# One-core attention and feed-forward block in FP32: masking moves from TensorE into VectorE's row maximum, FFN weight preparation moves to ScalarE, the first rotation's sum moves to VectorE, and the orders of all engines change

**Profiler page.** How to read it: one execution, slowest core, us unless ns; L and a number is a source line. 1 busy time by engine, 2 the same in 40 slices (tenths; PEclk the granted TensorE clock), 3 DMA queues, 4 the chain that set the end, 5 groups by cost and what they waited for, 6 DMA issues and landing times.

```text
span 289.1 us, 5187 instructions
## 1 busy us (share of the span) xinstructions
PE 267.8 (93%) x1531; PEld 211.5 (73%) x1531; DVE 231.7 (80%) x582; ACT 228.7 (79%) x390; POOL 166.3 (58%) x254
## 2 busy tenths in 40 slices
PE   8698799999999999999999999999999998999660
PEld 4577598897677868786888678867876777897430
DVE  2579979999987998789869896799799359254983
ACT  3366547637689778897899999689999989998992
POOL 3333215413343397376793988758829987899123
PEclk9969899999999999999999999999999999999995
DMA  7852462438639934573777237913693320202205
GB/s 183 144 75 59 127 78 48 87 78 189 177 76 238 171 56 94 133 175 75 119 172 177 69 77 200 224 24 82 174 224 88 84 72 1 73 2 73 73 3 145
DMA packets 58011, 31.94 MB, mean 110 GB/s; under 512 B 33408, under 2 KB 54400, under 8 KB 57984
## 3 DMA queue, kind: packets, MB, share of 16 engines
q1 hardware_dynamic: 57024, 30.76, 47.3%
q10 hardware_dynamic: 960, 0.85, 1.2%
HBM read 9.18 MB, written 4.19 MB: 46 GB/s over the span
## 4 chain that ended last, share of the span: by engine, by line
PE 83%; ACT 6%; DVE 5%; issue 4%; POOL 1%; ACTq 0%; POOLq 0%; DVEq 0%
PE pair L565 17%; PE bank L584 17%; PE bank L610 5%; PE bank L651 5%; PE bank L659 5%; PE bank L660 5%; PE bank L598 4%; PE pair L628 4%; PE pair L629 4%; ACT res L1051 3%; PE pair L668 2%; PE pair L641 2%; PE bank L617 2%; PE pair L643 2%; PE pair L642 2%
## 5 line engine op out<-in xcount | busy, mean ns | idle before, releaser
L378 POOL TENSOR_TENSOR hid_lo<-hid,hid_hi 128x1024 fp32r<-128x1024 f32 x28 | 66.4, 2389 | 27.8 <-ACT hid_hi L1024 27.8
L976 ACT ACTIVATE prob<-pair,negmax 128x128 f32<-128x128 f32 (+3 forms) x64 | 47.3, 742 | 18.8 <-DVE negmax L1430 15.1
L1430 DVE TENSOR_REDUCE negmax<-pair 128x1 f32<-128x128 f32 (+3 forms) x64 | 46.9, 748 | 12.0 <-PE pair L568 11.9
L584 PE MATMUL bank<-probT,xa 128*128 128x512 f32 (+3 forms) x160 | 54.7, 485 | 0.0
L584 PEld LDWEIGHTS bank<-probT,xa 128*128 128x128 f32 x160 | 28.9, 191 | 20.0 <-issue 15.6
L565 PE MATMUL pair<-qkT_hi 128*128 128x512 f32 (+3 forms) x96 | 39.5, 411 | 0.8 <-ACT tok L991 0.5
L1440 DVE STREAM_TRANSPOSE turned<-prob 128x128 f32<-128x128 f32 (+7 forms) x56 | 39.5, 725 | 0.6 <-ACT prob L976 0.6
L343 POOL TENSOR_TENSOR tok<-rot_cos,rot_sin 128x512 f32<-128x512 f32 x16 | 20.7, 1293 | 28.5 <-ACT tok L991 28.5
L565 PE MATMUL pair<-qkT_lo,qkT_hi 128*128 128x512 f32 (+3 forms) x96 | 33.3, 347 | 0.0
L565 PE MATMUL pair<-qkT_hi,qkT_lo 128*128 128x512 f32 (+3 forms) x96 | 33.3, 347 | 0.0
L1017 ACT ACTIVATE hid<-pair,b_sb,alpha 128x1024 f32<-128x1024 f32 x28 | 32.9, 1208 | 0.1
(11 more groups left out here) (117 smaller groups left out, 657.1 us busy)
## 6 DMA issues: line engine op xcount, KB each, us to landing
probT<-turned SPq DMA_DIRECT2D x96, 116.0 KB, 2.3
probT<-turned SPq DMA_DIRECT2D x128, 52.0 KB, 1.9
xq<-in_L_attn_x_dram SPq DMA_DIRECT2D x28, 128.0 KB, 3.7
xa<-in_L_attn_x_dram SPq DMA_DIRECT2D x7, 512.0 KB, 4.6
out_dram<-res SPq DMA_DIRECT2D x7, 512.0 KB, 3.2
hid<-in_L_ffn_w_dram SPq DMA_DIRECT2D x2, 256.0 KB, 3.2
out_dram<-res SPq DMA_DIRECT2D x2, 256.0 KB, 2.3
xa<-in_L_attn_x_dram SPq DMA_DIRECT2D x1, 256.0 KB, 3.6
```

The lines of the kernel that those rows point to most:

```text
L378: pool.tensor_tensor(hid_lo[:, j, :], hid[:, j, :], hid_hi[:, j, :].bitcast(F32), ALU.subtract).then_inc(s_hid_lo[j], 1)
L584: ins = pe.matmul(bank_of["px", g, c][:, 0:n * P], xa[c % 2][:, j, :], probT[g][:, :, TG * j:TG * j + n, :].rearrange("p n m i -> p m n i" ...
L976: act.activation(prob[r % 3][:, 0:(r + 1) * P], pair_of["score", r, c][:, slice(*columns(r))], ACT.Exp, bias=negmax[:, r:r + 1], accum_out ...
L1430: dve.tensor_reduce(negmax[:, r:r + 1], pair_of["score", r, c][:, slice(*columns(r))], axis=AX.X, op=ALU.max, negate=True).then_inc(s_max[ ...
```

**Old kernel.**

| what | value |
|---|---|
| time before, median of 3 runs (range) | 291.37 us (289.44 to 291.97) |
| the profiled execution: its time, its span | 290.87 us, 289.1 us |
| busy of the span: PE, PEld, DVE, ACT, POOL | 93%, 73%, 80%, 79%, 58% |
| mean granted TensorE clock | 0.971 |
| chain of waits: PE, ACT, DVE, issue, POOL | 83%, 6%, 5%, 4%, 1% |
| 10 to 20 us: PE, DVE, ACT busy, granted clock | 6.83, 6.74, 6.38 us, 0.66 |
| 20 to 30 us: PE, DVE, ACT busy, granted clock | 9.24, 9.68, 6.28 us, 1.00 |
| 30 to 40 us: PE, DVE, ACT busy, granted clock | 7.89, 8.81, 4.78 us, 0.83 |
| 60 to 80 us: PE, DVE, ACT busy, granted clock | 19.96, 19.76, 10.96 us, 1.00 |
| 110 to 140 us: PE, DVE, ACT busy, granted clock | 30.00, 26.17, 25.14 us, 1.00 |
| the copy of 128x1024 into tok on ScalarE, x16 | 1,025 ns each |
| the sum into tok on GpSimd, x16 | 1,293 ns each |
| VectorE's large steps of the FFN weights | 1.51 + 1.66 + 0.68 + 0.68 + 0.68 + 0.67 + 0.66 us |

**Task.**

```python
B, T, D, H = 8, 1024, 128, 512            # sequences, tokens, features, hidden width

def binarize(w):                          # value: mean |w| of the row, times sign(w)
    return jnp.mean(jnp.abs(w), axis=1, keepdims=True) * jnp.sign(w)

def attention(x, wq, wk, wv, wo):
    q, k, v = x @ wq[0], x @ wk[0], x @ wv[0]
    q, k = rope(q), rope(k)               # first 64 columns rotated, last 64 as they are
    s = (q * D**-0.5) @ (k * D**-0.5).T
    s = s - 1e30 * (i < j)                # causal mask
    return softmax(s) @ v @ wo

def rope(x):
    rot, skip = jnp.split(x, 2, axis=-1)
    even, odd = jnp.split(rot, 2, axis=-1)
    return jnp.concatenate([even * cos - odd * sin, even * sin + odd * cos, skip], -1)

x = layernorm(x + attention(x, wq, wk, wv, wo))
h = gelu(x @ binarize(w1).T + b1)
x = layernorm(x + h @ binarize(w2).T + b2)
```

**Modification.**

- The matmul that added the mask is gone. GpSimd prepares one row of 1,024 mask values, zero but for its last 128 columns. VectorE's row maximum becomes one tensor_tensor_reduce: it adds the end of the mask row to the scores, multiplies by -1, writes that back over the scores in PSUM, and keeps the minimum, which is the negated maximum. The exponential reads the negated scores with scale -1.
- The signs, the mean magnitudes and the copies of the turned signs of the FFN weights are made by ScalarE instead of VectorE.
- ScalarE's copy into tok takes only the 64 columns of each 128 that are not rotated. GpSimd's sum no longer waits for that copy; TensorE's turning of q and k waits for both.
- In the first sequence VectorE makes the two sums of the rotation; GpSimd makes them from the second sequence on.
- Three more warming matmuls stand ahead of the first turning of q and k, TensorE waits for 2 instead of 7 constants at the start, and the lists of SyncE, GpSimd, TensorE, ScalarE and VectorE have new orders throughout. The numbers of steps are otherwise unchanged.

The diff, cut to the steps that change and to the first lines of the new orders:

```diff
@@ -60,8 +60,7 @@
 
 
         ident = sb("ident", [P, P])
-        ident_bf = sb("ident_bf", [P, P], BF16)
-        mask_bf = sb("mask_bf", [P, P], BF16)
+        mask_row = sb("mask_row", [P, T], BF16)
         minus_half = sb("minus_half", [P, NT])
         cos_sb = sb("cos_sb", [P, NT, ROT])
         sin_sb = sb("sin_sb", [P, NT, ROT])
@@ -116,8 +113,7 @@
         ln2 = sb("ln2", [P, LN_STEPS, NT])
 
 
-        neg1 = hid[:, 0, 0:H].rearrange("p (f d) -> p f d", d=D)
-        neg2 = hid[:, 0, H:2 * H]
+        magnitude = hid[:, 0, 0:2 * H].rearrange("p (w h) -> p w h", w=2)
         sgn1 = hid[:, 1, 0:H].rearrange("p (f d) -> p f d", d=D)
         sgn2 = hid[:, 1, H:2 * H]
         w1_sb = hid[:, 2, 0:H].rearrange("p (f d) -> p f d", d=D)
@@ -295,14 +292,15 @@
         def _(pool):
 
             pool.memset(ident[:, :], 0.0).then_inc(s_const, 1)
-            pool.memset(ident_bf[:, :], 0.0).then_inc(s_const, 1)
-            pool.memset(mask_bf[:, :], 0.0).then_inc(s_const, 1)
+            pool.wait_ge(s_const, 1)
+            pool.affine_select(out=ident[:, :], in_=ident[:, :], compare_op=ALU.not_equal, fill=1.0,
+                               base=0, pattern=[[-1, P]], channel_multiplier=1).then_inc(s_const, 1)
+            pool.memset(mask_row[:, :], 0.0).then_inc(s_const, 1)
             pool.memset(minus_half[:, :], -0.5).then_inc(s_const, 1)
             pool.wait_ge(s_const, 4)
-            for m in (ident, ident_bf):
-                pool.affine_select(out=m[:, :], in_=m[:, :], compare_op=ALU.not_equal, fill=1.0,
-                                   base=0, pattern=[[-1, P]], channel_multiplier=1).then_inc(s_const, 1)
-            pool.affine_select(out=mask_bf[:, :], in_=mask_bf[:, :], compare_op=ALU.is_ge, fill=MASKED,
+
+            diagonal = mask_row[:, T - P:T]
+            pool.affine_select(out=diagonal, in_=diagonal, compare_op=ALU.is_ge, fill=MASKED,
                                base=0, pattern=[[-1, P]], channel_multiplier=1).then_inc(s_const, 1)
 
             for g, rows in enumerate(GROUPS):
@@ -338,7 +336,9 @@
                                    ALU.subtract).then_inc(s_xT_lo[h], 1)
 
             def rotation_sum(h, c):
-                pool.wait_ge(s_tok[h], c + 1)
+                pool.wait_ge(s_rot_mul[h], c + 1)
+                if c > 0:
+                    pool.wait_ge(s_qkT[2 * h + 1], c)
                 four = tok[:, TG * h:TG * (h + 1), :].rearrange("p n (j d) -> p n j d", d=D)
                 pool.tensor_tensor(four[:, :, :, 0:ROT], rot_cos[:, h, :, :, :], rot_sin[:, h, :, :, :],
                                    ALU.add).then_inc(s_rot_add[h], 1)
...
@@ -471,7 +469,7 @@
 
             pe.wait_ge(s_warm, 1)
             keep_warm(8)
-            pe.wait_ge(s_const, 7)
+            pe.wait_ge(s_const, 2)
 
             def wait_freed(task, i, c):
 
@@ -536,19 +534,19 @@
                 pe.matmul(bank_of["wvo", 0, 0][:, P:P + D], wvT, wo_sb, start=True, stop=True).then_inc(s_prep_pe, 1)
 
             def setup_turn_sgn1():
-                pe.wait_ge(s_prep, 3)
+                pe.wait_ge(s_signs, 1)
                 dst = next_bank("sgn", 0, 0)
                 for f in range(NF):
                     ins = pe.transpose(dst[:, f * P:(f + 1) * P], sgn1[:, f, :], ident[:, :])
-                ins.then_inc(s_prep_pe, 1)
+                ins.then_inc(s_signs_pe, 1)
 
             def setup_turn_sgn2():
-                pe.wait_ge(s_prep, 4)
+                pe.wait_ge(s_signs, 2)
                 dst = next_bank("sgn", 1, 0)
                 blocks = sgn2.rearrange("d (p f) -> d f p", f=NF)
                 for f in range(NF):
                     ins = pe.transpose(dst[:, f * P:(f + 1) * P], blocks[:, f, :], ident[:, :])
-                ins.then_inc(s_prep_pe, 1)
+                ins.then_inc(s_signs_pe, 1)
 
             def scores(r, c):
                 for n in (0, 1) if r < TG else (2, 3):
@@ -560,12 +558,9 @@
                 for lo, hi in ((first, min(last, BANK)), (BANK, last)):
                     if lo >= hi:
                         continue
-                    diagonal = hi == last
                     for n, (qp, kp) in enumerate(parts):
                         ins = pe.matmul(dst[:, lo:hi], qp[:, 0, me], kp[:, 1, lo - first:hi - first],
-                                        start=n == 0, stop=n == 2 and not diagonal)
-                    if diagonal:
-                        ins = pe.matmul(dst[:, hi - P:hi], ident_bf[:, :], mask_bf[:, :], start=False, stop=True)
+                                        start=n == 0, stop=n == 2)
                 ins.then_inc(s_score[r], 1)
 
             def weigh_group(g, first, last, c):
@@ -646,6 +641,7 @@
             def turn_qk(n, c):
 
                 pe.wait_ge(s_rot_add[n // 2], c + 1)
+                pe.wait_ge(s_tok[n // 2], c + 1)
                 dst = next_bank("qkT", n, c)
                 for t in range(TG):
                     ins = pe.transpose(dst[:, t * P:(t + 1) * P],
@@ -702,188 +698,189 @@
             keep_warm(4)
             project(0, 0)
             project(1, 0)
+            keep_warm(3)
             turn_qk(0, 0)
             turn_qk(1, 0)
             turn_qk(2, 0)
             scores(0, 0)
+            setup_turn_wv()
             scores(1, 0)
             scores(2, 0)
-            setup_turn_wv()
             scores(3, 0)
+            setup_wvo()
             turn_qk(3, 0)
-            setup_wvo()
             project(0, 1)
+            setup_turn_sgn1()
             project(1, 1)
+            setup_turn_sgn2()
             scores(4, 0)
             scores(5, 0)
+            turn_qk(0, 1)
             scores(6, 0)
+            scores(7, 0)
             turn_row(4, 0)
-            scores(7, 0)
-            setup_turn_sgn1()
...
@@ -974,7 +971,28 @@
                     else:
                         act.wait_ge(s_turned[last[0]], by_squares(*last))
                 act.activation(prob[r % 3][:, 0:(r + 1) * P], pair_of["score", r, c][:, slice(*columns(r))], ACT.Exp,
-                               bias=negmax[:, r:r + 1], accum_out=rowsum[:, r:r + 1]).then_inc(s_exp[r], 1)
+                               scale=-1.0, bias=negmax[:, r:r + 1], accum_out=rowsum[:, r:r + 1]).then_inc(s_exp[r], 1)
+
+            def setup_signs():
+                act.wait_ge(s_ffn_in, 16 * 4)
+                act.activation(sgn1, w1_sb, ACT.Sign).then_inc(s_signs, 1)
+                act.activation(sgn2, w2_sb, ACT.Sign).then_inc(s_signs, 1)
+
+            def setup_magnitudes():
+
+                act.wait_ge(s_ffn_in, 16 * 4)
+                for f in range(NF):
+                    act.activation(magnitude[:, 0, f * D:(f + 1) * D], w1_sb[:, f, :], ACT.Abs, scale=1.0 / D,
+                                   accum_out=alpha1[:, f:f + 1])
+                act.activation(magnitude[:, 1, :], w2_sb, ACT.Abs, scale=1.0 / H, accum_out=alpha2[:, 0:1]).then_inc(s_sums, 1)
+
+            def setup_weights():
+                act.wait_ge(s_signs_pe, 1)
+                act.activation(sgn1T[:, :, :].rearrange("p f m -> p (f m)"), bank_of["sgn", 0, 0][:, :], ACT.Copy)
+                act.wait_ge(s_signs_pe, 2)
+                act.wait_ge(s_sums, 2)
+                act.activation(sgn2T[:, :, :].rearrange("p f m -> p (f m)"), bank_of["sgn", 1, 0][:, :], ACT.Copy
+                               ).then_inc(s_weights, 1)
 
             def xT_high(h, c):
                 act.wait_ge(s_xT[h], c + 1)
@@ -988,7 +1006,8 @@
                 act.wait_ge(s_rot_mul[h], c + 1)
                 if c > 0:
                     act.wait_ge(s_qkT[2 * h + 1], c)
-                act.activation(tok[:, TG * h:TG * (h + 1), :].rearrange("p n c -> p (n c)"), pair_of["qk", h, c][:, :],
+                act.activation(tok[:, TG * h:TG * (h + 1), :].rearrange("p n (j d) -> p n j d", d=D)[:, :, :, ROT:D],
+                               pair_of["qk", h, c][:, :].rearrange("p (n j d) -> p n j d", j=2, d=D)[:, :, :, ROT:D],
                                ACT.Copy).then_inc(s_tok[h], 1)
 
             def pxT_copy(h, c):
@@ -1068,299 +1087,302 @@
             xT_high(0, 0)
             xT_high(1, 0)
             tok_copy(0, 0)
+            qkT_high(0, 0)
             tok_copy(1, 0)
-            qkT_high(0, 0)
             qkT_high(1, 0)
+            setup_signs()
+            qkT_high(2, 0)
             xT_high(0, 1)
-            qkT_high(2, 0)
+            exponentials(0, 0)
             xT_high(1, 1)
-            exponentials(0, 0)
             exponentials(1, 0)
             exponentials(2, 0)
+            exponentials(3, 0)
             qkT_high(3, 0)
-            exponentials(3, 0)
+            setup_magnitudes()
             tok_copy(0, 1)
+            setup_weights()
             tok_copy(1, 1)
             exponentials(4, 0)
+            exponentials(5, 0)
             xT_high(0, 2)
-            exponentials(5, 0)
+            exponentials(6, 0)
+            qkT_high(0, 1)
+            qkT_high(1, 1)
+            exponentials(7, 0)
```

(174 more changed lines are left out.)

841 lines of the change are left out of this document (389 added, 452 removed).

**Estimate beforehand.** The prediction had TensorE busy nearly throughout from about 40 to 260 us, with 83% of the chain of waits, and VectorE filling 88% of the steady stages. Sum: 291.4 - 3.2 - 1.5 - 2.5 = 284.2 us, between 279 and 290.

**Effect.** New time over old: 0.9597, so faster.

| | before | after |
|---|---|---|
| median of 4 runs (range) | 291.67 us (289.44 to 293.01) | 279.88 us (279.05 to 279.98) |
| ratio, 95% interval | | 0.9597 (0.9534 to 0.9660) |
| profiled execution: its time, its span | 290.87 us, 289.1 us | 279.05 us, 277.3 us |
| busy: PE, DVE, ACT | 267.8, 231.7, 228.7 us | 258.5, 228.6, 225.1 us |
| mean granted clock | 0.971 | 0.986 |

What follows compares the result with a forecast made beforehand.

Steps and rivals of the forecast that it cites:

- the new orders counted as nothing: Whole kernel: the new orders of the engines' lists, like the tail, were given no gain or loss in the sum.
- the mask matmul is worth 3.2 us in the saturated stretches: Steady stages, TensorE: 64 mask matmuls at about 0.07 us make 4.5 us; some 45 in saturated stretches save 3.2 us.
- VectorE pays 0.01 us a row, 0.5 us in all, for the fused maximum: Steady stages, VectorE: fused add, minimum and write-back priced from 677 and 685 ns rows; even 0.1 us a row makes 6.4 us.
- the strongest rival: Row maximum from 40 us on: fusing costs 0.3 us more, VectorE gains 19 us, about 295 us; slower by over 1%: 0.10.
- 1.5 us off the chain of the first rotation: Start: a VectorE sum of some 0.68 us replaces ScalarE's 1.03 us copy and GpSimd's 1.28 us sum, saving about 1.5 us.
- 2.5 us for weight preparation off VectorE: Start: VectorE, full there, loses at least 6.5 us of weight preparation to ScalarE; 2.5 us of it counted as gain.

**Why the forecast of a faster kernel held, and why its sum was too small.**

The forecast was 284.2 us from 291.4 us, a gain of 7.2 us. The kernel took 279.88 us against 291.67 us (ratio 0.9597, 0.9534 to 0.9660), a gain of 11.8 us. The direction held, and the time fell 0.9 us inside the favourable edge of the range of 279 to 290 us. The width of that range carried it, not the sum: the measured gain is 1.6 times the forecast one, and the sum's idea of parts that add up failed.

**The main cause.** The gain is not a sum of separate parts. It comes from new steps and new orders together. The new steps in the old orders took 287.2 us (ratio 0.9838). The old steps in the new orders took 299.3 us (ratio 1.0300), slower than the kernel before. Only both give 0.9597. In the profiled executions the start-up, up to the first output projection (the product with wvo), took 45.3 us before; the steps alone saved 4.8 us of it, the orders alone lost 7.0 us, and together they saved 6.8 us. From there to the end it took 243.8 us before, 243.9 us with the steps alone, 244.4 us with the orders alone, and 238.8 us with both: 5.0 us that neither half gives. One limit stands: with the orders alone, the places of VectorE's FFN weight steps had to be chosen, so how much slower than before that kernel is depends on this choice.

The parts taken out of the changed kernel one at a time show the same. The old orders cost 7.3 us, the mask matmul 5.5 us, the old first rotation 5.0 us and the weight steps on VectorE 9.8 us, by the medians: 27.6 us in all, out of a gain of 11.8 us.

**Step: the new orders counted as nothing.** This step failed. Taking them away cost 2.4%, about 7 us: 2.0 us in the start-up and 5.1 us from the first output projection to the end (243.9 against 238.8 us). With the new steps in the old orders the time freed on TensorE was not used: TensorE's share of the chain of waits fell from 83% to 44%, and VectorE (22%) and the issue of the DMAs that carry the turned squares (15%) took its place.

**Step: the mask matmul is worth 3.2 us in the saturated stretches.** The price of one was read rightly, 0.07 us from the gap in the chain and not the listed 235 ns. With the matmul put back into the changed kernel, the time rose to 285.4 us, and the stretch from the first to the last output projection grew by 4.3 us, 0.07 us for each of 64. That it stood as a term of its own was wrong: the same replacement alone in the kernel before gave 289.6 us, ratio 0.9971 (0.9920 to 1.0021), nothing clear of the noise.

**Step: VectorE pays 0.01 us a row, 0.5 us in all, for the fused maximum.** Nearly right, though the sum left the 0.5 us out. The instruction takes 758 ns on average against 748 for the plain one. An accumulator read of 138 ns follows each, which had not been foreseen, but the next instruction can start together with it: VectorE was busy 1.2 us longer with the fused maximum than with the plain one in the changed kernel (228.6 against 227.4 us), and 1.0 us longer in the kernel before (232.7 against 231.7 us). So the slower outcome named as the strongest rival, 295 us with VectorE as the limit, did not come; that figure was not worked out from rows either, as VectorE's 231.7 us and 19 us more are 251 us of busy time.

**Step: 1.5 us off the chain of the first rotation.** The durations were right: TensorE's first turning began at 11.15 us and not at 12.64 us. What was missed is the clock. Before, TensorE waited 2.5 us for copy and sum, and its granted clock then fell to 0.50 until almost 20 us, so that the first scores ran at half rate. After, it is 1.00 from the start to past 40 us. With the copy and GpSimd's sum put back for the first sequence, the clock fell to 0.50 from about 14 to 21 us, the first projection came 3.0 us later, and the median was 284.9 us (ratio 0.9718, wide interval of 0.9638 to 0.9798). Three more warming matmuls are not what keeps the clock: without them the kernel took 279.5 us, with the clock at 1.00. The table of the profile had shown the clock of 0.66 and 0.83; the sum had no term for it.

**Step: 2.5 us for weight preparation off VectorE.** Too small. With those steps back on VectorE the kernel took 289.7 us (ratio 0.9947), about 10 us more. A sign step that takes 0.69 us alone took 1.76 us over a GpSimd instruction (0.62 us on ScalarE), the sign steps held up a row maximum, TensorE stood still for 4.8 us, and the clock fell to 0.50 until about 38 us. In its profiled execution 7.8 us of the loss are in the start-up; the other 3.4 us lie between the first and the last output projection, where TensorE waited 2.0 us for a load of input tokens at 178.4 us and the clock fell again. How much of this belongs to the work and how much to the place that was chosen for it in the list stays open.

**What stays open.** Which of the many moves in the orders carries the gain behind the start-up was not tried. The stretch from the last output projection to the end grew from 26.4 to 28.9 us; two feed-forward steps with 8 matmuls moved into it (TensorE is busy there for 16.5 us and not for 13.5 us), so part of that is moved work, and the rest was not looked into.

**What to carry to other kernels.**

Price parts of a change together when they touch engines that wait for one another: here the steps alone gave 1.6%, the orders alone cost 3%, and both gave 4%. Read the granted clock of the start-up beside the busy shares; a wait of TensorE that a change shortens can be worth its own length and the half-rate stretch behind it. When a kernel is cut into stages at an instruction, check that the same work lies on each side of the cut in both kernels. Price a matmul by the gap that it leaves in the chain (0.07 us here), not by its listed duration (235 ns), and look for a second instruction behind any reduction that is fused with an elementwise step.

**What the runs showed of the hardware that was not expected.**

- The fused add, scale and minimum ran almost as fast as the plain maximum (692 against 677 ns at 512 columns) though it also reads a bf16 operand and writes PSUM. The accumulator read behind it is listed at 138 ns, but the next instruction can start together with it, and VectorE was busy only 1.0 to 1.2 us longer for 64 rows.
- Three warming matmuls before a wait changed nothing: with them and a wait of 2.57 us the clock still fell to 0.50, and without them and with a wait of 1.01 us it stayed at 1.00 (279.5 us against 279.9 us).
- In the middle of a dense stream a wait of 2.02 us for a load was enough: with the FFN weights back on VectorE, TensorE was idle from 178.4 to 180.4 us, and its clock was 0.91 in the mean from 180 to 182 us and 0.50 from 182 to 184 us.
- Sign steps of 512 columns in SBUF took VectorE 0.4 to 0.7 us alone and 1.5 to 1.8 us where GpSimd worked on SBUF at the same time; on ScalarE each took about 0.62 us.
